# A streaming cross-attention and a scan: sums turned back three steps late, fewer waits on TensorE, input blocks made by ScalarE

**Profile.** How to read it: one execution, slowest core, us unless ns; L and a number is a source line. 1 busy time by engine, 2 the same in 40 slices (tenths; PEclk the granted TensorE clock), 3 DMA queues, 4 the chain that set the end, 5 groups by cost and what they waited for, 6 DMA issues and landing times. The chain is left out here.

```text
span 1498.3 us, 28535 instructions
## 1 busy us (share of the span) xinstructions
PE 1442.7 (96%) x11057; PEld 1228.0 (82%) x11057; DVE 1070.5 (71%) x2051; ACT 827.8 (55%) x1578; POOL 607.0 (41%) x524
## 2 busy tenths in 40 slices
PE   8999999999999999999999999999998889999678
PEld 7888888888888888888888888888886879998558
DVE  5777777777777777777777777777785646677774
ACT  4666666666656666666666666666662236666221
POOL 4353434435343435353434343443420327765330
PEclk9999999999999999999999999999999799999889
DMA  5000000000000000000000000000013502111810
GB/s 190 2 25 2 1 26 1 26 1 26 1 26 1 26 2 26 2 26 2 26 2 25 2 6 21 1 26 1 1 54 132 200 23 87 56 59 35 340 74 4
DMA packets 11257, 59.41 MB, mean 40 GB/s; under 512 B 2346, under 2 KB 4723, under 8 KB 10100
## 3 DMA queue, kind: packets, MB, share of 16 engines
q1 hardware_dynamic: 11124, 57.59, 10.4%
HBM read 57.45 MB, written 0.13 MB: 38 GB/s over the span
## 5 line engine op out<-in xcount | busy, mean ns | idle before, releaser
L525 DVE TENSOR_TENSOR pT<-ps,pT 128x896 fp32r<-128x896 f32 x224 | 244.5, 1092 | 174.7 <-ACT pT L427 174.7
L344 POOL CAST V<-Vraw 128x512 fp32r<-128x512 f32 x189 | 115.5, 611 | 619.0 <-ACT Vraw L435 515.5
L427 ACT ACTIVATE pT<-ps 128x896 fp32r<-128x896 f32 x224 | 206.0, 920 | 152.3 <-PE ps L601 152.0
L435 ACT COPY Vraw<-ps 128x512 f32<-128x512 f32 x189 | 110.8, 586 | 263.8 <-PE ps L582 263.8
L345 POOL TENSOR_TENSOR V<-Vraw,V 128x512 fp32r<-128x512 f32 x189 | 242.2, 1281 | 15.1
L470 DVE TENSOR_REDUCE nmx<-ps 128x1 f32<-128x896 f32 x224 | 242.1, 1081 | 0.0
L615 PEld LDWEIGHTS ps<-pT,V 128*128 128x128 f32 x1568 | 215.8, 189 | 10.7 <-ACT d_kT L411 2.4
L404 ACT ACTIVATE prob<-ps,nm 128x896 f32<-128x896 f32 x224 | 224.2, 1001 | 0.0
L615 PE MATMUL ps<-pT,V 128*128 128x256 f32 x1568 | 221.1, 280 | 1.4 <-ACT d_kT L411 1.4
L478 DVE TENSOR_REDUCE osb<-ps 128x128 f32<-128x256 f32 x224 | 95.1, 424 | 101.0 <-PE ps L615 99.3
L671 PE MATMUL ps<-ident,prob 64*128 64x64 f32 x3136 | 145.8, 230 | 4.1 <-ACT prob L404 2.6
(11 more groups left out here) (319 smaller groups left out, 2478.7 us busy)
## 6 DMA issues: line engine op xcount, KB each, us to landing
raw<-in_ctxT SPq DMA_DIRECT2D x16, 896.0 KB, 4.6
d_raw<-in_ctxT SPq DMA_DIRECT2D x12, 896.0 KB, 4.7
w<-in_w SPq DMA_DIRECT2D x2, 4096.0 KB, 18.0
wg<-in_wg SPq DMA_DIRECT2D x1, 4352.0 KB, 17.3
wu<-in_wu SPq DMA_DIRECT2D x1, 4352.0 KB, 26.9
wd<-in_wd SPq DMA_DIRECT2D x1, 4352.0 KB, 37.1
e_ea<-in_alog SPq DMA_DIRECT2D x1, 2048.0 KB, 7.4
d_mrow<-in_mask SPq DMA_DIRECT2D x14, 112.0 KB, 4.6
```

The lines of the kernel that those rows point to most:

```text
L344: link(pool, nc.gpsimd.tensor_copy(v_high(g, i), by_head(Vraw[:, j % 2, :])), "pool_chain")
L427: nc.scalar.activation(by_row(pT[u % 2][:, :, 0, :]), pT_ps, ACT.Copy).then_inc(sem("pTh_ready"), 1)
L525: nc.vector.tensor_tensor(by_row(pT[u % 2][:, :, 1, :]), pT_ps, by_row(pT[u % 2][:, :, 0, :]).bitcast(F32), ALU.subtract).then_inc(sem("pT ...
```

**Old kernel.**

| | value |
| --- | --- |
| time, median of 3 (lowest to highest) | 1496.01 us (1495.39 to 1496.62) |
| the profiled execution, time and span | 1500.16 us, 1498.3 us |
| granted TensorE clock, mean | 0.983 |
| 100 to 1050 us (inside the attention): PE, DVE, ACT, POOL busy | 943.6, 705.7, 585.7, 389.0 us of 950 |
| granted clock in that stretch | 1.00 |
| scan, from its first norm to its last block | about 1392 to 1443 us |

**Computes.**

```python
q = x1 @ Wq
kv = x2 @ Wkv
k, v = jnp.split(kv, 2, axis=-1)
q, k, v = map(_split_heads, (q, k, v))
attn = jnp.einsum('bhid,bhjd->bhij', q, k) * SCALE
attn = jax.nn.softmax(attn, axis=-1)
out = jnp.einsum('bhij,bhjd->bhid', attn, v)
...
delta = jax.nn.softplus(dt_inter @ W_dt + b_dt)
A = -jnp.exp(A_log)
log_delta_A = jnp.clip(delta[..., None] * A[None, None], LOG_EPS, CLAMP)
delta_A = jnp.exp(log_delta_A)
delta_B_u = delta[..., None] * B_ssm[:, :, None, :] * x[..., None]
log_dA = jnp.log(jnp.clip(delta_A, 1e-07, None))
log_R = jnp.cumsum(log_dA, axis=1)
R = jnp.exp(jnp.minimum(log_R, CLAMP))
exp_neg_log_R = jnp.exp(jnp.minimum(-log_R, CLAMP))
S = jnp.cumsum(delta_B_u * exp_neg_log_R, axis=1)
h = R * S
y = jnp.einsum('bln,bldn->bld', C_ssm, h) + x * D
```

**Patch.** In the attention, `osb` becomes two buffers in the tile `xn`, and the sum of step u-3 instead of u-2 is turned back in step u. `update_sums` moves by one step with it. At the end the last three steps keep their waits. TensorE no longer waits: before the probabilities' transposes for `pTl_ready` (from step 4 on); before `turn_sums` for `o_added`; before `scores` for `kl_ready`; before `values` for `vraw_ready`; before `weighted_sum` for `pTl_ready`, and, where another wait stands before the next use of the bank, for `o_added`.

```diff
@@ -210,7 +210,7 @@
         Vraw = sb("Vraw", [P, 2, WG], F32, keep)
         prob = sb("prob", [P, 2, HK], F32, keep)
         pT = [sb(f"pT{i}", [P, NT, 2, P], F32R, keep) for i in range(2)]
-        osb = sb("osb", [P, P], F32, keep)
+        osb = [v["xn"][:, i * P:(i + 1) * P] for i in range(2)]
         nm = sb("nm", [P, 2, H0], F32, keep)
         nmx = sb("nmx", [P, 1], F32, keep)
         al = sb("al", [P, 8], F32, keep)
@@ -475,12 +475,12 @@
 
                 def add_parts(u):
                     dve.wait_ge(sem("pv_done"), u + 1)
-                    nc.vector.tensor_reduce(osb[:, :], OT_ps.rearrange("p (a q) -> p q a", a=2), AX_X,
+                    nc.vector.tensor_reduce(osb[u % 2], OT_ps.rearrange("p (a q) -> p q a", a=2), AX_X,
                                             ALU.add).then_inc(sem("o_added"), 1)
 
                 def update_sums(u):
                     h, b = u % H0, u % 8
-                    dve.wait_ge(sem("p_turned"), u + 3)
+                    dve.wait_ge(sem("p_turned"), u + 4)
                     sums = U[:, h, :].rearrange("p (s c) -> p s c", s=2)
                     nc.vector.scalar_tensor_tensor(sums, sums, al[:, b:b + 1], O_ps,
                                                    ALU.mult, ALU.add).then_inc(sem("u_added"), 1)
@@ -526,7 +526,9 @@
                                             by_row(pT[u % 2][:, :, 0, :]).bitcast(F32), ALU.subtract).then_inc(sem("pTl_ready"), 1)
                     if u % 2 == 1 and u + 1 < steps:
                         max_step(u + 1)
-                    if u >= 2:
+                    if u >= 3:
+                        update_sums(u - 3)
+                    if u == steps - 1:
                         update_sums(u - 2)
                     if u >= H0:
                         dve.wait_ge(sem("u_added"), u - H0 + 1)
@@ -536,8 +538,10 @@
                         max_step(u + 2)
                     if u >= 1:
                         add_parts(u - 1)
-                    if u >= steps - H0 + 3 and u % 2 == 1:
-                        scale_sums((u - (steps - H0) - 3) // 2)
+                    if u >= steps - H0 + 4 and u % 2 == 0:
+                        scale_sums((u - (steps - H0) - 4) // 2)
+                    if u == steps - 1:
+                        scale_sums(PAIRS - 2)
                 update_sums(steps - 2)
                 add_parts(steps - 1)
                 update_sums(steps - 1)
@@ -596,15 +600,17 @@
                     mm.then_inc(sem("scores_done"), 1)
 
                 def turn_sums(u):
-                    pe.wait_ge(sem("o_added"), u + 1)
+                    if u >= steps - 3:
+                        pe.wait_ge(sem("o_added"), u + 1)
                     for s, rows in enumerate(halves):
-                        mm = nc.tensor.transpose(O_ps[:, s, :], osb[rows, :], ident[rows, rows])
+                        mm = nc.tensor.transpose(O_ps[:, s, :], osb[u % 2][rows, :], ident[rows, rows])
                     return mm
 
                 def weighted_sum(u):
                     h, g = u % H0, u // HG
-                    pe.wait_ge(sem("pTl_ready"), u + 1)
-                    if u >= 1:
+                    if u == steps - 1:
+                        pe.wait_ge(sem("pTl_ready"), u + 1)
+                    if u >= 1 and (u == steps - 1 or not (u + 1 in v_steps or u + 1 in later_at)):
                         pe.wait_ge(sem("o_added"), u)
                     if h % HG == 0:
                         if g == 0:
@@ -662,28 +668,25 @@
                 for u in range(steps):
                     h, g = u % H0, u // HG
                     pe.wait_ge(sem("exp_done"), u + 1)
-                    if u >= 1:
+                    if u >= 4:
+                        pe.wait_ge(sem("u_added"), u - 3)
+                    elif u >= 1:
                         pe.wait_ge(sem("pTl_ready"), u)
-                    if u >= 3:
-                        pe.wait_ge(sem("u_added"), u - 2)
                     for k in range(NT):
                         for s, rows in enumerate(halves):
                             mm = nc.tensor.transpose(pT_ps[:, s, k, :],
                                                      prob[:, :, :].rearrange("p a n -> p (a n)")[rows, k * P:(k + 1) * P],
                                                      ident[rows, rows])
-                    if u >= 2:
-                        mm = turn_sums(u - 2)
+                    if u >= 3:
+                        mm = turn_sums(u - 3)
                     mm.then_inc(sem("p_turned"), 1)
                     if u % 2 == 1 and u + 1 < steps:
-                        pe.wait_ge(sem("kl_ready"), u + 3)
                         scores((u + 1) // 2)
                     if u in v_steps:
                         j = v_steps.index(u)
                         gn, i = g + 1, V_AT.index(u % HG)
                         if j == 0:
                             pe.wait_ge(sem("first_vl"), NT)
-                        else:
-                            pe.wait_ge(sem("vraw_ready"), j)
                         if u >= 2:
                             pe.wait_ge(sem("o_added"), u - 1)
                         if gn % 2 == 0 and i == 0:
@@ -706,6 +709,9 @@
                             pe.wait_ge(sem("vraw_ready"), v_steps.index(u) + 1)
                         if u in later_at:
                             pe.wait_ge(sem("dkT_ready"), later_at.index(u) + 1)
+                        if u == steps - 1:
+                            pe.wait_ge(sem("u_added"), u - 2)
+                            turn_sums(u - 2).then_inc(sem("p_turned"), 1)
                         weighted_sum(u - 1)
                     if u == steps - 1:
                         pe.wait_ge(sem("consts_ready"), 1)
```

```diff
@@ -915,22 +921,22 @@
         ea = sb("e_ea", [P, D * NST], F32, own)
         dtT = sb("e_dtT", [DTR, P], F32, own)
         bc = sb("e_bc", [P, 2 * NST], F32, own)
-        z = sb("e_z", [P, D], F32, own)
-        pos = sb("e_pos", [P, D], F32, own)
-        u = sb("e_u", [P, D], F32, own)
-        s1 = sb("e_s", [P, D], F32, own)
-        s2 = sb("e_s2", [P, D], F32, own)
-        poly = sb("e_poly", [P, D], F32, own)
+        spare = [x[:, :, :].rearrange("p k n -> p (k n)") for x in v["d_kT"][0:2]]
+        z, pos, u = (spare[0][:, W + i * D:W + (i + 1) * D] for i in range(3))
+        s1, s2, poly = (spare[1][:, W + i * D:W + (i + 1) * D] for i in range(3))
+        y = z
         delta = sb("e_delta", [P, D], F32, own)
         dx = sb("e_dx", [P, D], F32, own)
-        y = sb("e_y", [P, D], F32, own)
-        la = [sb(f"e_la{i}", [P, W], F32, own) for i in range(NB)]
+        la = [x[:, 0:W] for x in spare] + [sb(f"e_la{i}", [P, W], F32, own) for i in range(2, NB)]
         R = [sb(f"e_R{i}", [P, W], F32, own) for i in range(2)]
         inv = [sb(f"e_inv{i}", [P, W], F32, own) for i in range(2)]
-        g = [x[:, :, :].rearrange("p k n -> p (k n)")[:, 0:W] for x in v["d_kT"][0:2]]
+        g = sb("e_g", [P, D * NST], F32, own)
 
         def cn(x):
             return x.rearrange("p (c n) -> p c n", n=NST)
+
+        def g_of(n):
+            return g[:, n * W:(n + 1) * W]
 
         def over_states(x):
             return x.unsqueeze(2).broadcast_to([P, BD, NST])
@@ -952,29 +958,18 @@
             @block.gpsimd
             def _(pool):
                 norm_pool(pool, 4)
-                def inputs(n):
-                    b, cols = n % 2, slice(n * BD, (n + 1) * BD)
-                    if n >= 2:
-                        pool.wait_ge(sem("sum_done"), n - 1)
-                    nc.gpsimd.tensor_tensor(cn(g[b][:, :]), over_states(dx[:, cols]), over_channels(bc[:, 0:NST]),
-                                            ALU.mult).then_inc(sem("g_ready"), 1)
-
                 pool.wait_ge(sem("dx_ready"), 1)
                 pool.wait_ge(sem("bc_ready"), 1)
-                inputs(0)
                 pool.wait_ge(sem("ea_done"), 1)
 
-                for n in range(2, NB):
+                for n in range(1, NB):
                     nc.gpsimd.tensor_tensor(cn(la[n][:, :]), over_states(delta[:, n * BD:(n + 1) * BD]),
                                             cn(ea[:, n * W:(n + 1) * W]), ALU.mult).then_inc(sem("la_product"), 1)
-                inputs(1)
                 for n in range(NB):
                     b = n % 2
                     pool.wait_ge(sem("R_ready"), n + 1)
                     nc.gpsimd.tensor_tensor(cn(R[b][:, :]), cn(R[b][:, :]), over_channels(bc[:, NST:2 * NST]),
                                             ALU.mult).then_inc(sem("CR_ready"), 1)
-                    if n + 2 < NB:
-                        inputs(n + 2)
 
             @block.scalar
             def _(act):
@@ -982,6 +977,11 @@
                 nc.scalar.activation(u[:, :], u[:, :], ACT.Exp, scale=-1.0).then_inc(sem("u_ready"), 1)
                 act.wait_ge(sem("alog_in"), 16)
                 nc.scalar.activation(ea[:, :], ea[:, :], ACT.Exp).then_inc(sem("ea_done"), 1)
```

(15 more changed lines are left out.)

**Predicted.** The prediction took TensorE to bound the attention. Its gains of 29 (turn), 7 (dropped wait) and 4 us (scan) sum to 40 us, giving 1456 us, 8 in 10 between 1438 and 1480.

**After the run.** Faster: a run takes 2.4% less time than it did.

| | before | after |
| --- | --- | --- |
| time, median (lowest to highest) | 1496.32 us (1495.39 to 1500.62), 4 runs | 1460.88 us (1457.22 to 1466.23), 4 runs |
| ratio after to before | | 0.976, 95% interval 0.9724 to 0.9797 |
| profiled execution, time and span | 1500.16 us, 1498.3 us | 1462.08 us, 1460.4 us |

The account below looks back on a forecast made before the run.

Parts of the forecast that it names:

- The size in a step: Attention, steps with values: the turn's two loads end 0.15 us sooner with the sum a step older; 196 x 0.15 = 29 us.
- The steps that gain nothing: Attention, 28 steps without values: the keys already wait up to 0.3 us for VectorE's low part, so no gain.
- The dropped waits: Attention, ahead of the probabilities' transposes: one wait less gives 0.03 us, 224 x 0.03 = 7 us; others nothing.
- The scan: In the scan VectorE loses a product of 2.95 us, GpSimd an input block of 2.06; 4 of these 5 us gained.
- The way to a slower kernel that the forecast named: ScalarE's 16 strided activations at 1 us each, some 10 us late, and no gain in the attention: 1506 us; slower 0.03.

**Why the prediction was right, and where it was not.**

**The main cause.** The forecast was 40 us, and the kernel got 35.4 us faster. Some 28 to 29 us of that come because TensorE no longer stops in the middle of its transposes, in each step of the attention that makes values, for an add that VectorE has only just begun. With the sum turned back three steps late and every wait kept, the kernel took 1467.4 us instead of 1498.5; with the whole change but that one wait on the newest add put back, it took 1495.3 us.

**The size in a step: right.** The forecast read from the timeline that the turn's two loads stood 0.15 us later than the pace of the 14 before them. Steps became 0.15 us shorter, 5.70 to 5.55 us and 4.44 to 4.29. That ScalarE and VectorE would not take it back was right too: the copy of the turned probabilities hangs on the turn itself, so the chain to the next exponential moved with it, and the exponential ends 0.17 us ahead of its transposes before and after.

**The steps that gain nothing: right.** The forecast left out the 28 steps without values, in which the keys wait for VectorE anyway. They take 3.35 us before and 3.34 after, and the keys' waits got 0.15 us longer. The forecast had 29 us for 196 steps of 0.15; the attention got 29.45 us shorter. That the two agree within 0.5 us is in part luck: 28.0 us were measured in the 212 steps from step 4 to step 216, 185 of them with values, and the rest lies in the first and last steps, where two executions of the same code differ by 1.6 us.

**The dropped waits: wrong.** The forecast gave one wait less ahead of the probabilities' transposes 0.03 us in each step, 7 us in all, on the reading that waits met long ago lie open behind the exponential. With the waits dropped alone the kernel took 1496.3 us, a ratio of 0.9991 (0.9976 to 1.0006); from step 4 to step 216 it was 1045.3 us, and 1045.2 with all waits, and the gap behind the exponential stayed at 0.16 to 0.17 us. The stretch of 0.13 us between the last load of the weighted sum and the first of the transposes stayed as well. What fills these gaps wasn't taken apart; it is not the number of waits.

**The scan: the product taken off VectorE was right, the size too large.** The forecast took 4 of the 5 us that VectorE (2.95) and GpSimd (2.06) lose. The stage with the new scan took 49.0 us in three profiles, and with the old one 50.5, 51.2 and 52.0; with the new scan alone the kernel was 1.6 to 5.2 us faster. The first inverse block (the factors of the inputs) starts 2.86 us earlier in the stage: that is VectorE's product. What becomes of it is seen best against the old scan of 52.0 us, in the kernel with the late turn alone, where TensorE's clock went the same way as in the kernel after. Against it the new scan is 2.85 us ahead at the first block and 2.97 at the end: the work taken off VectorE arrives whole, and that taken off GpSimd brings 0.1 us, where the forecast needed 1. (In the profile of the kernel before, one of GpSimd's input blocks ran beside a product of VectorE, which took 2.03 us instead of 1.23, so there it was 0.8 us.) Against that profile the stage is only 1.49 us shorter, because the clock was low for a shorter time in it: TensorE stands idle for 3.11 us ahead of the first sum of the inputs, before and after, and then runs at a granted clock of 0.50. In that execution this ended within the first four matmuls (3.48 us, then 1.88 for the next four), and in the kernel after the first eight were slow (3.78 and 3.09 us), as they were in the other old scan. By the third block the lead of 2.86 us had shrunk to 1.40. In the last block, whose four matmuls took 2.87 us before and 3.58 after, another 0.7 us went, about what GpSimd's part had given. What is missing between these two profiles is the clock, and no effect of the new code.

**What the forecast left out: the clock behind that idle stretch.** It costs the scan more than the change gives. With 18 instead of 5 filler matmuls in the idle stretch the clock stayed at 1.00, and in the one execution measured the scan took 44.75 us instead of 49.01. The Trainium skill, page "TensorE: Matmul & The Clock Gate", section "Part 1: The HAM clock gate", says that the throttled state is the default and that activity releases it; the traces agree, with 0.50 after the idle 3.11 us and 1.00 when it was filled.

**What the sum did not have.** The attention's 28 to 29 us and 2 to 3 us of the scan make 30 to 32. The rest of the 35.4, and more in the two profiles (3.9 us in the band stage, 2.4 in the last), comes from stages whose code is the same, and made up for part of the 7 us that the dropped waits did not bring: that the total came so near is partly luck. The time of a kernel goes with TensorE's mean granted clock from one execution to the next. With that one wait on the add put back, eight executions took 1494.9 to 1499.8 us at 0.984 to 0.989, and two 1487.0 and 1487.1 us at 0.993. The kernel before had 0.982 to 0.989 in its 25, the kernel after 0.991 or 0.992 in three of four (1457.2 to 1462.1 us); the fourth had 0.985 and took 1466.2 us, which is about 32 us below the 1498.0 to 1499.3 of the kernel before at 0.985, as the parts say. The last stage takes 52.9 or about 55 us, and did so with the old scan too. The band stage took 30.1 to 31.7 us in all profiles with the late turn (31.7 with the add's wait put back too) and 33.8 to 35.1 in the three without it. In the kernel before, its granted clock falls to 0.50 some 17.6 us after the norm, and its mean over the stage is 0.80; in the kernel after, it falls after 23.3 us, and the mean is 0.94. Whether the late turn's other tail shifts that, or whether it is chance in a few executions, stays open: no run told them apart.

**The way to a slower kernel that the forecast named did not come.** It needed 1 us for each of the 16 strided activations of ScalarE, and they took 0.52, ready at 1380.37 us when their first reader came at 1382.83. At 1 us each they would have been ready at 1388.1, some 5 us late and not 10, so this way was also put too dear. The Trainium skill, page "ScalarE: Activation LUTs", section "Rules for kernel authors", budgets about 0.3 us and 0.83 ns an element, which makes an estimate of 0.51 us for 256 elements; the trace agrees with 0.52.

**What to carry to other kernels.**

A wait on a short operation of another engine can hide in the middle of a run of short instructions; here it cost 0.15 us in seven steps of eight, and 28 us in all. Compare the pace of the loads ahead of it with the start of what stands behind it, even where the profile calls the engine 96% busy and doesn't name the wait. Give such a result one more step and one more buffer, and leave alone the waits that were met long ago. When a stage is shortened by taking work off one engine, look at what TensorE does meanwhile: filling an idle stretch of 3 us ahead of its matmuls took 4.3 us off the scan (one execution), and the product taken off VectorE about 3. And before a difference of a few microseconds between two profiles is put down to the code, compare the clock in both, or take a second profile of the same code: the same old scan took 50.5 and 52.0 us.

**What the runs showed of the hardware.**

- An fp32 scale of 128x1024 on VectorE took 0.68 us when GpSimd was idle and 2.3 us (4.65 for two) while GpSimd ran a product of two SBUF operands. The Trainium skill, page "GPSIMD Engine Reference", section "Specifications", says that GpSimd shares its SBUF interfaces with VectorE and contends with some of VectorE's instructions; this agrees, and here it makes a factor of 3.4.
- The same code of the last stage took 52.9 us at a mean granted clock of 0.97 and 55.1 to 55.3 us at 0.92 to 0.93. Four fp32 matmuls of 128x512 took 3.78 us at a granted clock of 0.50 and 1.98 at 1.00.
- Waits in TensorE's sequence that were met before they were reached cost nothing that can be seen. With them dropped, the 212 steps from step 4 to step 216 took 1045.3 us, and 1045.2 and 1045.4 in two kernels that have them; the medians of the whole kernel differ by -2.1 us, with an interval from -3.6 to +0.9.
- A wait that was not met held the two loads behind it until 0.06 us after the end of the add, in the kernel before and with the wait put back: 0.59 us from the first transpose, and 0.43 without it.
